# Combining chunks in six accumulators instead of four, the last chunk in two halves

### What is the reference?

```python
def step(h, xr):                       # one line of 8 x 32 positions
    xi = xr.transpose(0, 2, 1).reshape(b * L, c)
    out = _gru_step(xi, h, wih, whh)   # three gates from xi and h
    ctx = out.reshape(b, L, c).transpose(0, 2, 1)
    h_new = jnp.tanh(_conv1d(ctx, cw, cb))...   # three taps along the line
    return (h_new, ctx)

context_map = jnp.concatenate([ctx_above, ctx_below, ctx_left, zeros], axis=1)
out = jnp.einsum('bchw,oc->bohw', context_map, w_comb) + b_comb[None, :, None, None]
x = x + out
```

### What was edited?

Two banks are added to the four, those of the convolutions. The first six chunks are now taken direction by direction, the fifth and sixth once the convolutions' last results have been read. The ring of the other chunks has six banks. The last chunk is computed and summed as two halves of one row (256 columns), each in a bank of its own; its store is still one, behind both halves.

```diff
--- before.py
+++ after.py
@@ -39,7 +39,7 @@
 CHUNKS = H // CHUNK_ROWS
 STORE_CHUNKS = 2
 STORE_ROWS = STORE_CHUNKS * CHUNK_ROWS
-RING = 4
+RING = 6
 COMB_SET = SETS - 1
 
 ACT_IMAGES = (1, 4)
@@ -179,7 +179,7 @@
         rz_bank = [bank(f"rz_bank_{k}") for k in range(DIRS)]
         n_bank = [bank(f"n_bank_{k}") for k in range(DIRS)]
         conv_bank = [bank(f"conv_bank_{i}") for i in range(2)]
-        y_bank = [rz_bank[0], n_bank[0], rz_bank[1], n_bank[1]]
+        y_bank = [rz_bank[0], n_bank[0], rz_bank[1], n_bank[1], conv_bank[0], conv_bank[1]]
         peak_bank = [conv_bank[0], n_bank[2]]
         avg_bank, var_bank = conv_bank[1], rz_bank[0]
 
@@ -351,7 +351,7 @@
                     .then_inc(y_stored, 16)
             for part in range(STORE_CHUNKS):
                 c = STORE_CHUNKS * whole + part
-                sp.wait_ge(y_summed, c + 1)
+                sp.wait_ge(y_summed, c + 1 + (CHUNK_ROWS - 1 if c == CHUNKS - 1 else 0))
                 sp.dma_start(out_d[:, :, c * CHUNK_ROWS:(c + 1) * CHUNK_ROWS, :].rearrange("b c h w -> c b (h w)"),
                              y_sb[:, whole, :, part * CHUNK_ROWS * W:(part + 1) * CHUNK_ROWS * W]) \
                     .then_inc(y_stored, 16)
@@ -790,14 +790,24 @@
             blocks(dve, steps, (1, 1))
 
 
-            for c in range(CHUNKS):
+            def sum_rows(c, first, end):
+
+                start = c % STORE_CHUNKS * CHUNK_ROWS
+                nc.vector.scalar_tensor_tensor(
+                    y_sb[:, c // STORE_CHUNKS, :, (start + first) * W:(start + end) * W],
+                    y_bank[(c + first) % RING][:, 0:(end - first) * W * B].rearrange("p (s b) -> p b s", b=B),
+                    descale[:, COMB_SET:COMB_SET + 1],
+                    x32[:, :, c * CHUNK_ROWS + first:c * CHUNK_ROWS + end, :].rearrange("p b h w -> p b (h w)"),
+                    ALU.mult, ALU.add).then_inc(y_summed, 1)
+
+            for c in range(CHUNKS - 1):
                 dve.wait_ge(y_ready, c + 1)
                 dve.wait_ge(x_biased, c + 1)
-                part = c % STORE_CHUNKS
-                nc.vector.scalar_tensor_tensor(
-                    y_sb[:, c // STORE_CHUNKS, :, part * CHUNK_ROWS * W:(part + 1) * CHUNK_ROWS * W],
-                    y_bank[c % RING][:].rearrange("p (s b) -> p b s", b=B),
-                    descale[:, COMB_SET:COMB_SET + 1], residual(c), ALU.mult, ALU.add).then_inc(y_summed, 1)
+                sum_rows(c, 0, CHUNK_ROWS)
+            dve.wait_ge(x_biased, CHUNKS)
+            for row in range(CHUNK_ROWS):
+                dve.wait_ge(y_ready, CHUNKS + row)
+                sum_rows(CHUNKS - 1, row, row + 1)
 
         @block.tensor
         def _(pe):
@@ -945,13 +955,14 @@
                 last.then_inc(conv_ready[k], 1)
 
 
-            def chunk_part(c, k):
-                rows = slice(c * CHUNK_ROWS, (c + 1) * CHUNK_ROWS)
-                out = y_bank[c % RING][:].rearrange("p (h w b) -> p h w b", h=CHUNK_ROWS, b=B)
+            def chunk_part(c, k, first=0, end=CHUNK_ROWS):
+                rows = slice(c * CHUNK_ROWS + first, c * CHUNK_ROWS + end)
+                out = y_bank[(c + first) % RING][:, 0:(end - first) * W * B] \
+                    .rearrange("p (h w b) -> p h w b", h=end - first, b=B)
 
                 def ctx_part(p):
                     if k == 2:
-                        cells = slice(1 + c * CHUNK_ROWS, 1 + (c + 1) * CHUNK_ROWS)
+                        cells = slice(1 + rows.start, 1 + rows.stop)
                         return ctx_store[:, 2, :, p, cells, :].rearrange("p w h b -> p h w b")
                     return ctx_store[:, k, rows, p, 1:1 + LINE, :]
 
@@ -1008,6 +1019,10 @@
             pe.wait_ge(npre_done[1], STEPS - 1)
             for c in (2, 3):
                 chunk_part(c, 0)
+            for k in range(DIRS):
+                pe.wait_ge(h_done[k], STEPS - 1)
+            for c in (4, 5):
+                chunk_part(c, 0)
 
             pe.wait_ge(ctx_lo_done[1], STEPS)
             for c in range(RING):
@@ -1015,11 +1030,18 @@
             pe.wait_ge(ctx_lo_done[2], STEPS)
             for c in range(RING):
                 chunk_part(c, 2).then_inc(y_ready, 1)
-            for c in range(RING, CHUNKS):
+            for c in range(RING, CHUNKS - 1):
 
                 pe.wait_ge(y_summed, c - RING + 1)
                 for k in range(DIRS):
                     last = chunk_part(c, k)
+                last.then_inc(y_ready, 1)
+
+            c = CHUNKS - 1
+            for row in range(CHUNK_ROWS):
+                pe.wait_ge(y_summed, c + row - RING + 1)
+                for k in range(DIRS):
+                    last = chunk_part(c, k, row, row + 1)
                 last.then_inc(y_ready, 1)
```

### What did one profiled run look like?

One profiled execution on the slowest core, in us unless ns is written; L12 is line 12 of the kernel. 1 busy time (PEld: TensorE's weight loads), 2 busy tenths in 40 slices (PEclk: granted clock), 3 DMA queues, 4 the chain that ended last, 5 costly groups with the idle time before them and its releaser, 6 DMA issues.

```text
span 345.0 us, 7730 instructions
## 1 busy us (share of the span) xinstructions
PE 321.6 (93%) x2725; PEld 261.2 (76%) x2725; DVE 294.0 (85%) x781; ACT 252.6 (73%) x587; POOL 11.0 (3%) x24
## 2 busy tenths in 40 slices
PE   0589689999999999999999999999999999999995
PEld 0237568888888888888888888888888888874442
DVE  0878999999999999999989989888888888896342
ACT  5879988888888878788777777777777777767600
POOL 2540000000000000000000000000000000000000
PEclk9999999999999999999999999999999999999999
DMA  7900000000000000000000000000000000000555
GB/s 296 409 10 4 0 2 0 2 1 3 2 0 2 3 0 3 2 0 3 0 0 0 0 0 0 0 0 0 0 0 0 0 0 0 0 2 24 171 151 143
DMA packets 11251, 10.61 MB, mean 31 GB/s; under 512 B 2528, under 2 KB 9824, under 8 KB 11232
## 3 DMA queue, kind: packets, MB, share of 16 engines
q1 hardware_dynamic: 11232, 10.36, 8.9%
HBM read 6.16 MB, written 4.19 MB: 30 GB/s over the span
## 4 chain that ended last, share of the span: by engine, by line
PE 83%; DVE 6%; ACT 6%; DMA 2%; issue 1%; POOL 1%; POOLq 0%; SPq 0%; ACTq 0%; DVEq 0%
PE rz_bank L849 22%; PE conv_bank L849 17%; PE rz_bank L852 11%; PE n_bank L849 11%; PE conv_bank L852 8%; PE n_bank L852 5%; DMA x<-x_dram 2%; PE rz_bank L958 2%; PE n_bank L960 2%; PE n_bank L958 2%; PE rz_bank L960 2%; PE n_bank L962 2%; PE rz_bank L962 2%; ACT w_parts L439 1%; ACT ctx_store L445 1%
## 5 line engine op out<-in xcount | busy, mean ns | idle before, releaser
L849 PE MATMUL conv_bank<-ctx_store,w_parts 128*128 (+1 forms) x558 | 106.9, 273 | 4.7 <-DVE ctx_store L711 2.0
L849 PE MATMUL rz_bank<-x_rows,w_parts 128*128 128x256 f16 (+1 forms) x384 | 78.6, 273 | 0.4 <-ACT x_rows L453 0.4
L849 PE MATMUL rz_bank<-h_parts,w_parts 128*128 128x256 f16 x372 | 76.1, 273 | 0.8 <-DVE w_parts L634 0.8
L488 ACT ACTIVATE nval<-npre 128x256 f32<-128x256 f32 x93 | 38.7, 416 | 52.0 <-DVE npre L718 52.0
L476 ACT ACTIVATE rz<-rz_bank,descale 128x512 f32<-128x512 f32 x96 | 65.9, 686 | 9.2 <-PE rz_bank L849 1.4
L849 PEld LDWEIGHTS conv_bank<-ctx_store,w_parts 128*128 128x128 f16 x558 | 54.0, 97 | 18.6 <-DVE ctx_store L711 3.0
L852 PE MATMUL conv_bank<-ctx_store,w_parts 128*128 (+1 forms) x279 | 66.0, 273 | 0.0
L706 DVE SCALAR_TENSOR_TENSOR npre<-n_bank,descale,rz 128x256 f32<-128x256 f32 x93 | 45.0, 484 | 15.6 <-ACT rz L476 14.4
L852 PE MATMUL rz_bank<-x_rows,w_parts 128*128 128x256 f16 (+1 forms) x192 | 52.2, 273 | 0.0
L493 ACT ACTIVATE hval<-conv_bank,biases,descale 128x256 f32<-128x256 f32 x93 | 51.4, 553 | 0.0
L849 PE MATMUL n_bank<-x_rows,w_parts 128*128 128x256 f16 (+1 forms) x192 | 47.1, 273 | 0.0
(11 more groups left out here) (90 smaller groups left out, 408.9 us busy)
## 6 DMA issues: line engine op xcount, KB each, us to landing
x<-x_dram SPq DMA_DIRECT2D x8, 512.0 KB, 8.8
out_dram<-x_rows SPq DMA_DIRECT2D x7, 512.0 KB, 3.3
ctx_store<-weights_dram SPq DMA_DIRECT2D x3, 576.0 KB, 4.9
out_dram<-x_rows SPq DMA_DIRECT2D x2, 256.0 KB, 2.6
ctx_store<-weights_dram SPq DMA_DIRECT2D x1, 192.0 KB, 12.1
biases<-biases_dram SPq DMA_DIRECT2D x1, 2.0 KB, 11.7
```

The source lines that it names most:

```text
L488: nc.scalar.activation(nval[k][:], npre[k][:], ACT.Tanh).then_inc(n_done[k], 1)
L849: last = nc.tensor.matmul(out, w_block(HI, k, n), parts(hi_or_lo), start=start, stop=stop and hi_or_lo == LO, skip_group_check=True)
```

### How long did it take before?

| what | value |
|---|---|
| median of 3 runs | 346.21 us (346.2 to 346.48) |
| the profiled execution | 346.73 us, its span 345.0 us |
| granted TensorE clock | 0.999 of full speed |
| TensorE busy | 321.6 us (93%) |
| VectorE busy | 294.0 us (85%) |
| ScalarE busy | 252.6 us (73%) |
| 16 sums of a chunk, 128x512 | 750 ns each |
| last ScalarE read of a convolution's bank (L493) | starts at 306.36 us, takes 0.55 us |
| last product of the combining (L962) | starts at 340.85 us |
| a weight load (PEld, 128x128) | 98 ns |
| stores | 7 of 512 KB, 3.3 us to landing; 2 of 256 KB, 2.6 us |

### Faster or slower?

About level: a run takes 0.16% less time than it did.

| kernel | median | runs |
|---|---|---|
| before | 346.15 us (345.97 to 346.55) | 16 |
| changed | 345.61 us (345.37 to 345.98) | 16 |

The ratio is 0.9984, 95% interval 0.9976 to 0.9991: 0.54 us or 0.16% faster, within the 0.2% that the prediction called "within", and clear of no change. The profiled execution took 345.75 us, its span is 344.0 us (before: 346.73 and 345.0), and the granted TensorE clock is 0.999.

What follows compares the result with a forecast made beforehand. Behind the recurrences TensorE was taken as the limit, with 144 full-width combining products, one every 0.216 us. Holes 0.28 plus last sum 0.27 less half-width products 0.04 made 0.51 us off 346.21: 345.70 us, range 345.40 to 346.15.

Steps and rivals of the forecast that it cites:

- within: Whole kernel: a time within 0.2% of the old one, chance 0.70, against faster 0.23 and slower 0.07.
- The two holes: TensorE ahead of the second and third directions' parts: starts at 312.46 and 315.16 could be 312.28 and 315.06; 0.28 us saved.
- twelve more products: Combining: twelve part products now ahead of each direction's turn, 1.3 us and more of work, cover both holes.
- the first idle time: TensorE ahead of the first combining product: 0.4 us, the stretch's only idle time in the list of waits, left alone.
- The borrowed accumulators: Convolution accumulators are free in time: ScalarE's last read starts at 306.36 us, takes 0.55, long before 312.3.
- The ring: Waits on summed chunks: a deeper ring gives nothing, since VectorE idles 1.19 us ahead of each sum, waiting for TensorE.
- The last sum: Kernel's end: VectorE's last sum shrinks from 0.75 us to about 0.48, saving 0.27 us.
- The price of half-width products: Last chunk: eighteen half-width products at about 0.11 us each against nine at 0.216, 0.04 us more.
- the strongest case for a slower kernel: Half-width products no longer hide weight loads of 0.10 us, cost 0.21 each: 1.8 us more, about 347.5; slower's chance 0.07.
- The store's tail: After the last sum: the final store is issued when the sum ends, and its landing of 2.6 us stays.
- 0.28 + 0.27 - 0.04 = 0.51 us: Total gain: holes plus shorter last sum less half-width cost, off 346.21 us, giving 345.70 us, 0.15%.

### Why was the prediction right?

**The cause.** The changed kernel took 345.61 us against 346.15, a ratio of 0.9984 (0.9976 to 0.9991). Two things made the difference, each shown by itself. With six chunks taken direction by direction and the last chunk left whole, the way from the first combining product to the end of the last sum fell from 33.32 to 33.01 us: TensorE no longer stands idle while VectorE writes the last contexts. With the last chunk halved in the old four accumulators it fell from 33.32 to 33.07 us: the last sum is 0.27 us shorter and the half-width products cost 0.03 us more. That second part is read from the traces; its times alone (ratio 0.9995, 0.9986 to 1.0004) don't prove it. Both together gave 32.76 us, and the two parts, 0.31 and 0.25 us, add up to the 0.56 us measured.

**The two holes.** The prediction read them off the starts of the products: one 0.40 us behind its forerunner and one 0.32, where 0.216 is the pace, each right behind VectorE's last write of a context. It put them at 0.28 us. Removing them alone gave 0.31 us; the start after each hole also came 0.01 us late. In the changed kernel the products of the second direction start 1.16 us after their context is complete, those of the third 2.35 us. The prediction spoke of twelve more products ahead of each direction's turn. Two more chunks are six products, 1.3 us, ahead of the second direction, and six further ones ahead of the third, which is why the second margin is twice the first; its 1.3 us was right for the second. Its reading that the first idle time, 0.43 us, is the only one that the list of waits names holds for the products' rows alone. A product's duration reaches 0.16 us past the next start, so that holes of 0.19 and 0.10 us hide there but for 0.02 us. The rows of the weight loads name both: 0.51 and 0.43 us of waiting for VectorE's write, at 312.45 and 315.15 us. With only two chunks ahead the holes grew to 1.57 and 1.31 us, and the kernel took 348.4 us.

**The borrowed accumulators.** The prediction had those of the convolutions free in time. In the changed kernel ScalarE's last read of one starts at 305.92 us and takes 0.56, and the first combining product into one starts at 311.84, at the pace of 0.22 us behind the product ahead of it.

**The ring.** The prediction said that a deeper ring gives nothing, since VectorE idles 1.19 us ahead of each sum, waiting for TensorE (so it does ahead of the last eleven of 16). With six accumulators in the ring but only four chunks taken by direction the kernel took 346.11 us against 346.14, ratio 1.0 (0.9991 to 1.0009). The two added banks matter only because they let two more chunks hold unfinished sums while the other directions run.

**The last sum.** It was sized after another VectorE operation of 256 columns that reads an accumulator, 0.48 us, and takes 0.48 us, against 0.75: the 0.27 us forecast. The Trainium skill ("VectorE: DVE Perf Modes", "The TRN2 errata — SBUF-src ops pay a fixed extra latency per instruction") prices a VectorE operation out of PSUM at 120 cycles and one more per column at 0.96 GHz. Its slope agrees here: by an estimate from it 128 columns are 0.133 us, and the sums of 128, 256 and 512 columns take 0.35, 0.48 and 0.75 us. Its total, by the same estimate 0.66 us for 512 columns, is the distance at which sums follow one another here (317.87, 318.53 and 319.19 us), not the 0.75 us that the last one adds to the path.

**The price of half-width products.** The forecast was that 18 half-width products cost 0.04 us more in all than nine full-width ones; it is 1.97 against 1.94 us. The weight load of 98 ns ahead of each product, which was the strongest case for a slower kernel, isn't a floor of the products' distance: with the last chunk in four quarters its 36 products started 56 ns apart and the kernel took 345.54 us. The Trainium skill ("TensorE: Matmul & The Clock Gate", "Back-to-back issue gap") puts the gap of isolated products at columns / 2.4 + 2.5 ns; the trace agrees at all three widths, with 56, 109 and 216 ns. The same section has about 81 ns for a stream of 128-column products with their weight loads, where 56 ns were measured.

**What follows the last sum.** The store's tail was forecast to stay as it is; from the end of the last sum to the end of the span it is 2.98 us before, 2.97 us after. Because the first six chunks become ready together and later, the first store is issued at 319.30 us instead of 317.46. That cost nothing: the stores keep up, and the last still starts 0.03 us behind the last sum (at 341.06 us; before at 342.05).

**The sum and the odds.** The prediction gave 0.28 + 0.27 - 0.04 = 0.51 us; the medians moved by 0.54. It started from 346.21 us, the median of three runs, where 16 runs gave 346.15; that is 0.06 of the 0.09 us between 345.70 and 345.61. The chance of 0.7 on "within 0.2%" was well placed, but only because all terms were small: nothing in this change could reach TensorE's work, 144 full-width products of 0.216 us, 31 us of the last 36.

### What carries over to other kernels?

- Small idle times of a pipelined TensorE don't show in the rows of its products. Look at the rows of its weight loads too, which named both holes here, and size them by the starts of the products against the pace: 0.40 and 0.32 us against 0.216 were worth 0.31 us, where the loads' own waits add up to 0.9 us.
- More accumulators help when they put independent work ahead of a late operand, not when they only deepen a ring whose consumer already waits. Count what stands ahead: two chunks left holes of 1.57 and 1.31 us, four left 0.19 and 0.10, six none.
- At the end of a kernel only the last piece's drain counts, so cut the last piece alone. The gain is the slope of the draining operation (0.13 us from 256 columns to 128, 0.27 from 512 to 256), and narrower products cost almost nothing down to 128 columns. Measure such a gain from an anchor where the two programs begin to differ: the spans said 1.0 us, the changed part 0.56.

### What did the runs show of the hardware that was not expected?

- Products of 128 columns, each with a weight load of its own that the profile records at 0.10 us, started 0.056 us apart, 36 times in a row. The recorded duration of a weight load is not what a product must at least cost; why the loads overlap so far wasn't tested.
- A releaser can be misnamed. In the changed kernel the list of waits puts 3.2 us ahead of VectorE's first sum down to ScalarE's adding of the bias:

```profile
DVE x_rows L796 <- ACT x L565: 3.2, 1, 3.2
```

That sum waits for its chunk as well. The chunk's last product is the third of those that begin at 317.02 us, so it starts at 317.45 and ends at 317.83; the sum starts at 317.87. The first of ScalarE's 16 additions, the only one that this sum waits for, starts at 314.10 us and takes 0.71, so it was done 3 us earlier. TensorE ended the wait.
